# The first head's query/key preparation moved into the front stage, and two hidden tiles moved ahead of the last decoded weight piece

## The edit

The halves of the first head's query and key weights, its four projections for the first batch, their rotations, sums and upper and lower halves are issued in the front: the weight halves after the 18th of 24 hidden tiles, the projections between the last up product and the last chunk's down products, into the four gate and up banks, the rotations ahead of the last addition. The heads block skips these for the first unit. Buffers and semaphores for it now outlive the front (they are gathered in a class `QueryKeys`, which holds the same instructions as before). Two hidden tiles (`EARLY = 2`) are issued ahead of the last piece: on DVE after its 3rd and 5th of seven selections, on ACT and POOL ahead of its halves. The wait for the stored values moves from ACT to POOL.

```diff
+    def rotate(self, dve, m, ps):
+        mat, c = m % 2, m // 2
+        r = slice(c * CH, (c + 1) * CH)
+        dve.scalar_tensor_tensor(out=self.rot[:, 0, m % 2, :], in0=ps[:, :], scalar=self.bias[:, mat:mat + 1],
+                                 in1=self.cos[:, r], op0=ALU.add, op1=ALU.mult)
+        for a, b in ((0, 64), (64, 0)):
+            last = dve.scalar_tensor_tensor(
+                out=self.rot[b:b + 64, 1, m % 2, :], in0=ps[a:a + 64, :],
+                scalar=self.bias[a:a + 64, mat:mat + 1], in1=self.sin[a:a + 64, r],
+                op0=ALU.add, op1=ALU.mult)
+        last.then_inc(self.rot_done, 1)
 front_block, ACT:
-            off, cols = PIECES[-1]
-            act.wait_ge(sel_done, 7 * len(PIECES))
-            act.activation(w_hi[:, off:off + cols], ...)
             for n in range(done, NV):
                 values(n)
-            for c in range(G):
-                for i in range(IT):
-                    hidden(c, i)
+            for i in range(EARLY):
+                hidden(0, i)
+            upper_weights(len(PIECES) - 1)
+            for n in range(EARLY, G * IT):
+                hidden(n // IT, n % IT)
+                if n == 3 * IT - 1:
+                    act.wait_ge(sel_done, 7 * len(PIECES))
+                    first.weights_upper(act, 0)
+                    first.biases(act)
+            for m in range(4):
+                act.wait_ge(first.rotsum_done, m + 1)
+                first.upper(act, 0, m)
 front_block, POOL:
+            for i in range(EARLY):
+                hidden(0, i)
+            lower_weights(len(PIECES) - 1)
+            for n in range(EARLY, G * IT):
+                hidden(n // IT, n % IT)
+                if n == 3 * IT - 1:
+                    pool.wait_ge(sel_done, 7 * len(PIECES))
+                    first.weights_lower(pool, 0)
+            for c in range(2):
+                for m in (2 * c, 2 * c + 1):
+                    pool.wait_ge(first.rot_done, m + 1)
+                    first.rotation_sum(pool, m)
+                for m in (2 * c, 2 * c + 1):
+                    pool.wait_ge(first.qkhi_done, m + 1)
+                    first.lower(pool, 0, m)
 front_block, DVE:
                         n += 1
+                        if m == len(PIECES) - 1 and n - 7 * m in (3, 5):
+                            hidden(0, (n - 7 * m - 3) // 2)
+            def rotate(m):
+                dve.wait_ge(first.proj_done, m + 1)
...
+                if m >= 2:
+                    dve.wait_ge(first.qklo_done, m - 1)
+                first.rotate(dve, m, xtb[m])
+
+            for n in range(EARLY, G * IT):
+                hidden(n // IT, n % IT)
+                if n == G * IT - 1:
+                    dve.wait_ge(sel_done, 7 * len(PIECES))
+                    for m in range(4):
+                        rotate(m)
+                if n % IT == IT - 1:
+                    add_down(n // IT)
 front_block, PE, behind the gate and up products of a chunk:
+                if c == G - 1:
+                    pe.wait_ge(first.wlo_done, 1)
+                    for m in range(4):
+                        pe.wait_ge(h_done, G * IT - 1 if m in (0, 2) else G * IT)
+                        first.project(pe, 0, m, xtb[m])
                 wait(pe, acc_done, c)
                 for i in range(IT):
                     down_products(c, i)
 heads_block:
+        def prepared(w):
+            return isinstance(w.h, int) and 2 * w.h + w.o == 0
...
-                    if not w.exists():
+                    if not w.exists() or prepared(w):
                         return
```

More of the change, by code:

```diff
@@ L36 @@
 LUT = 16
+PIECE = IT * D // 4
+IDX = 2 * KT * INTER + IT * D
+DECODE = IDX + 2 * 4 * PIECE + 2 * (LUT // 2 - 1) * PIECE
+PREPARED = 2 * 2 * S + 4 * CH + 4 * KT * DH
 HID = 640
@@ L244, in lower, with halves_of, weights_upper, biases @@
                            ALU.subtract).then_inc(self.wil_done, 1)
-def front_block(nc, x, idx, lut, b_o, w_qkv, v_scr, ident_d, acc, xt_hi, xt_lo, ident, load_first_head):
+@dataclass
+class QueryKeys:
+    raw: object
+    cos: object
+    sin: object
+    xt_hi: object
+    xt_lo: object
+    halves: object
+    bias: object
+    rot: object
+    qk_hi: list
+    qk_lo: list
+    raw_in: object
+    tables_in: object
+    whi_done: object
+    wlo_done: object
+    proj_done: object
+    rot_done: object
+    rotsum_done: object
+    qkhi_done: object
+    qklo_done: object
+    MQKV = KT * DH
+    def halves_of(self, i):
+        return self.halves[:, i, :, :, :]
+    def weights_upper(self, act, n):
+        act.wait_ge(self.raw_in, n * 16 + 16)
+        act.activation(self.halves_of(0), self.raw[:, 0:2 * self.MQKV].rearrange(
+            "p (m k n) -> p m k n", m=2, k=KT), ACT.Copy).then_inc(self.whi_done, 1)
+    def biases(self, act):
+        act.activation(self.bias[:, :], self.raw[:, 3 * self.MQKV:RAW], ACT.Copy).then_inc(self.whi_done, 1)
+    def weights_lower(self, pool, n):
+        pool.wait_ge(self.whi_done, n * 2 + 1)
+        pool.tensor_tensor(self.halves_of(1),
+                           self.raw[:, 0:2 * self.MQKV].rearrange("p (m k n) -> p m k n", m=2, k=KT),
+                           self.halves_of(0).bitcast(F32), ALU.subtract).then_inc(self.wlo_done, 1)
+    def project(self, pe, batch, m, bank):
+        c = m // 2
+        w_hi, w_lo = self.halves_of(0), self.halves_of(1)
+        r = slice(batch * S + c * CH, batch * S + (c + 1) * CH)
+        split_products(pe, bank[:, :],
+                       [(w_hi[:, m % 2, kt, :], w_lo[:, m % 2, kt, :], self.xt_hi[:, kt, r], self.xt_lo[:, kt, r])
+                        for kt in range(KT)]).then_inc(self.proj_done, 1)
+    def rotate(self, dve, m, ps):
[9 more added lines that the diff above has]
+        last.then_inc(self.rot_done, 1)
+    def rotation_sum(self, pool, m):
+        a = self.rot[:, 0, m % 2, :]
+        pool.tensor_tensor(a, a, self.rot[:, 1, m % 2, :], ALU.add).then_inc(self.rotsum_done, 1)
+    def upper(self, act, batch, m):
+        c = m // 2
+        act.activation(self.qk_hi[batch][:, m % 2, c * CH:(c + 1) * CH], self.rot[:, 0, m % 2, :],
+                       ACT.Copy).then_inc(self.qkhi_done, 1)
+    def lower(self, pool, batch, m):
+        c = m // 2
+        r = slice(c * CH, (c + 1) * CH)
+        pool.tensor_tensor(self.qk_lo[batch][:, m % 2, r], self.rot[:, 0, m % 2, :],
+                           self.qk_hi[batch][:, m % 2, r].bitcast(F32), ALU.subtract).then_inc(self.qklo_done, 1)
@@ L250, in front_block @@
+def front_block(nc, x, idx, lut, b_o, w_qkv, v_scr, ident_d, acc, xt_hi, xt_lo, ident, load_first_head,
+                idx_sb, bit, cand, first):
     G = 4
@@ L266, in sem @@
             return ctx.enter_context(nc.semaphore(name))
+        sb("f_decode", [P, DECODE - PREPARED])
         stats = sb("f_stats", [P, T, 6])
@@ L348, in front_block @@
         ACT_CANDS = 6
+        EARLY = 2
         def bias_row(q):
@@ L451, in hidden @@
                 act.wait_ge(gate_done, c * IT + i + 1)
-                if c == 0 and i == 0:
-                    for k in range(4):
-                        act.wait_ge(v_stored[k], 16 * NV // 4)
                 if c or i >= 2:
@@ L462, in hidden, with upper_weights @@
                 act.activation(ht_hi[0:m, i, :], h32[0:m, i % 2, :], ACT.Copy).then_inc(hhi_done, 1)
+            def upper_weights(m):
+                off, cols = PIECES[m]
+                act.wait_ge(sel_done, 7 * (m + 1))
+                act.activation(w_hi[:, off:off + cols], candidate(m, 0, cols), ACT.Copy).then_inc(whi_done, 1)
             roots(0)
@@ L492, in _ @@
                 if m:
[L493 to L496, removed]
-            off, cols = PIECES[-1]
-            act.wait_ge(sel_done, 7 * len(PIECES))
-            act.activation(w_hi[:, off:off + cols], candidate(len(PIECES) - 1, 0, cols),
-                           ACT.Copy).then_inc(whi_done, 1)
+                    upper_weights(m - 1)
             for n in range(done, NV):
                 values(n)
-            for c in range(G):
-                for i in range(IT):
-                    hidden(c, i)
+            for i in range(EARLY):
[10 more added lines that the diff above has]
+                first.upper(act, 0, m)
         @block.gpsimd
@@ L523, in value_weights, with lower_weights @@
                                    ALU.subtract).then_inc(wvlo_done, 1)
+            def lower_weights(m):
+                off, cols = PIECES[m]
+                pool.wait_ge(whi_done, m + 1)
+                pool.tensor_tensor(w_lo[:, off:off + cols], candidate(m, 0, cols),
+                                   w_hi[:, off:off + cols].bitcast(F32), ALU.subtract).then_inc(wlo_done, 1)
             def hidden(c, i):
@@ L528, in hidden @@
                 pool.wait_ge(hhi_done, c * IT + i + 1)
+                if c == 0 and i == 0:
+                    for k in range(4):
+                        pool.wait_ge(v_stored[k], 16 * NV // 4)
```

(80 more changed lines are left out.)

7 lines of the change are left out of this document (removed).

## The program it belongs to

```python
xn = layernorm(x)
# attention: 16 heads of 128
q, k, v = (einsum("bpd,hde->bphe", xn, W) + b for W, b in three)
q, k = rotary(q, cos, sin), rotary(k, cos, sin)
scores = einsum("bqhd,bkhd->bhqk", q, k) / sqrt(128)
scores = where(causal, scores, 0)
m = max(abs(scores), -1)
a = sign(scores) * exp(abs(scores) - m)
a = a / (sum(abs(a), -1) + 1e-6)
attn = einsum("bqhd,hdm->bqm", einsum("bkhd,bhqk->bqhd", v, a), W_O) + b_O
# feed-forward: weights are looked up in a table of 16 values by index
gate, up = xn @ lut[gate_idx].T, xn @ lut[up_idx].T     # 256 -> 688
ffn = (silu(gate) * up) @ lut[down_idx].T               # 688 -> 256
x = x + attn + ffn
```

## The kernel as it stood

| what | value |
|---|---|
| median of 3 runs | 1230.92 us (1227.86 to 1235.57) |
| the profiled execution: time, span | 1232.51 us, 1230.8 us |
| PE busy | 1173.3 us (95%) |
| DVE, ACT, POOL busy | 972.3, 959.5, 931.3 us |

### One profiled run, no edit

One profiled execution on the slowest core, in us unless ns is written; L12 is line 12 of the kernel. 1 busy time (PEld: TensorE's weight loads), 2 busy tenths in 40 slices (PEclk: granted clock), 3 DMA queues, 4 the chain that ended last, 5 costly groups with the idle time before them and its releaser, 6 DMA issues. The chain is left out here.

```text
span 1230.8 us, 21042 instructions
## 1 busy us (share of the span) xinstructions
PE 1173.3 (95%) x6434; PEld 980.0 (80%) x6434; DVE 972.3 (79%) x2082; ACT 959.5 (78%) x2036; POOL 931.3 (76%) x941
## 2 busy tenths in 40 slices
PE   6999899869999999999999999999999999888998
PEld 4778788647888888888888888888888888766888
DVE  6777312267999999999999899999999999769765
ACT  3788522248999999999999999999999999974432
POOL 1544422379999999999999999999999999845321
PEclk9999999878999999999999999999999999998879
DMA  6454300103011010110101101011010100001001
GB/s 211 167 180 154 104 1 1 30 1 99 10 44 36 18 49 6 52 35 18 35 19 53 30 23 35 19 52 31 22 36 18 53 18 23 18 1 60 1 18 52
DMA packets 56205, 56.36 MB, mean 46 GB/s; under 512 B 2976, under 2 KB 44320, under 8 KB 56096
## 3 DMA queue, kind: packets, MB, share of 16 engines
q1 hardware_dynamic: 55280, 54.42, 13.9%
q10 hardware_dynamic: 816, 0.60, 0.2%
HBM read 36.14 MB, written 18.87 MB: 45 GB/s over the span
## 5 line engine op out<-in xcount | busy, mean ns | idle before, releaser
L1168 POOL TENSOR_TENSOR a_g<-a_g,a_e 128x128 f32<-128x128 f32 (+7 forms) x256 | 361.7, 1428 | 5.4 <-ACT a_e L1027 2.7
L1235 DVE CUSTOM_DVE_ANT_0 a_e<-a_scores,a_g 128x128 f32<-128x128 f32 (+7 forms) x256 | 189.9, 756 | 27.2 <-issue 13.5
L1264 DVE SCALAR_TENSOR_TENSOR l_rot<-a_bank,a_bias,a_sin 64x512 f32<-64x512 f32 x256 | 192.0, 750 | 3.7
L1027 ACT ACTIVATE a_e<-a_e,a_nmax 128x128 f32<-128x128 f32 (+7 forms) x256 | 192.2, 778 | 0.0
L1036 ACT ACTIVATE a_e<-a_g 128x128 f32<-128x128 f32 (+7 forms) x256 | 176.2, 688 | 13.6 <-POOL a_g L1168 13.1
L1403 PE MATMUL a_bank<-ident,a_g 128*128 128x128 f32 x1152 | 169.9, 275 | 9.2 <-POOL a_g L1168 4.0
L1018 ACT ACTIVATE a_g<-a_scores 128x128 f32<-128x128 f32 (+7 forms) x256 | 162.7, 651 | 17.7 <-PE a_scores L80 13.5
L1183 POOL TENSOR_TENSOR l_rot<-l_rot 128x512 f32<-128x512 f32 x128 | 165.2, 1290 | 11.8 <-DVE l_rot L1264 11.7
L1403 PEld LDWEIGHTS a_bank<-ident,a_g 128*128 128x128 f32 x1152 | 136.2, 141 | 23.5 <-POOL a_g L1168 8.4
L1318 DVE SCALAR_TENSOR_TENSOR acc<-a_bank,a_rec,acc 128x256 f32<-128x256 f32 x256 | 107.0, 478 | 28.0 <-PE a_bank L1446 28.0
L78 PE MATMUL a_bank<-xt_hi,a_w_hi 128*128 128x512 f32 x256 | 108.5, 424 | 7.8 <-DVE l_rot L1264 4.2
(11 more groups left out here) (246 smaller groups left out, 3362.7 us busy)
## 6 DMA issues: line engine op xcount, KB each, us to landing
v_scr<-f_v_out SPq DMA_DIRECT2D x64, 256.0 KB, 2.4
a_v<-v_scr SPq DMA_DIRECT2D x32, 512.0 KB, 4.6
a_raw<-in_w_qkv SPq DMA_DIRECT2D x16, 385.5 KB, 3.3
acc<-in_x SPq DMA_DIRECT2D x4, 512.0 KB, 7.1
a_raw_o<-in_w_o SPq DMA_DIRECT2D x16, 128.0 KB, 2.1
out<-acc SPq DMA_DIRECT2D x8, 256.0 KB, 2.1
f_raw_v<-in_w_qkv SPq DMA_DIRECT2D x3, 518.0 KB, 5.5
f_idx<-in_idx SPq DMA_DIRECT2D x2, 688.0 KB, 10.3
```

The source lines that it names most:

```text
L1027: act.activation(r, r, ACT.Exp, bias=nmax[:, w.batch, t:t + 1], scale=1.0).then_inc(exp_done, 1)
L1168: pool.tensor_tensor(a, a, e[:, t % 4, 0:(t + 1) * P], ALU.mult).then_inc(mult_done, 1)
L1235: dve.tensor_tensor_reduce(e[:, j % 4, 0:(j + 1) * P], scores[j % 2][:, score_columns(j)], g[:, j % 4, 0:(j + 1) * P], SCALE, 0.0, ALU.mul ...
L1264: last = dve.scalar_tensor_tensor(out=rot_b[b:b + 64, m % 2, :], in0=ps[a:a + 64, :], scalar=bias[a:a + 64, mat:mat + 1], in1=sin[a:a + 64 ...
```

## On the chip

Run time went down by 1.7%.

The changed kernel takes 1212.62 us (median of 4 runs, 1210.99 to 1214.12); the kernel before, with one more run beside it, 1232.08 us. The ratio is 0.9829, 95% interval 0.981 to 0.9848: 1.7% faster, 19.5 us.

What follows compares the result with a forecast made beforehand. The prediction took two short stretches where the matrix engine runs out of work as what matters: 12.5 us at the seam plus 3 us from early tiles, about 15.5 us, giving 1215.5 us, range 1209 to 1224.

Steps and rivals of the forecast that it cites:

- The price in the front: 24 matmuls, 5.5 us: In the front, ahead of the last down products: the moved projections' 24 matmuls, issued without a gap, cost 5.5 us.
- The end of the front 6.5 us later: End of the front: second rotation pair waits, last lower half about 1 us after the addition; 6.5 us later, near 242.6.
- Scoring starts at once, and the second batch's first rotation comes 12 to 13 us earlier at the seam: Between front and heads: first score near 243, nine us earlier; second batch's first rotation near 246, 12 to 13 us earlier.
- Two hidden tiles early, about 3 us: Before the last decoded piece: two hidden tiles go first, removing nearly all of PE's 3.31 us idle, about 3 us.
- From there the heads run as before: After the second batch's first rotation: heads unchanged, so the gain reaches the end; no further gain was counted.
- The two forecast stretches: Front-to-heads seam and gap before the last decoded piece, where PE runs out of work: 12.5 and 3 us gained.
- The way to the other side, the chain in series ahead of the barrier: Front's end: chain fully serial, down products wait, heads gain nothing; about 6 us more, 1237 us; no separate chance.
- The rival that it is mostly PE's clock: Seam, rival from the extra-matmul follow-up: gain mostly the clock no longer falling; 10 us or more, ratio 0.992 or less; no chance given.

## Afterwards

### Why the prediction was right

The time fell by 19.5 us, where 15.5 us were forecast; 1215.5 us was forecast and 1212.62 measured, inside the range. The main cause of the gain: the first head's projection, rotation and splitting no longer stand as a bare chain between the front and the first scores, but run largely beside the last down products. From the last hidden tile to the second batch's first rotation it takes 21.09 us in place of 32.39. With all of the new work in the front except that the four projections stood behind the down products, the kernel took 1220.8 us in place of 1212.62; with the moved preparation alone and no early tiles, 1215.34 us, against 1232.95 us before. Being in another block gave only part of the gain; for the rest the work had to be under PE's down products.

*The price in the front: 24 matmuls, 5.5 us.* Right. From the last hidden tile to the last addition it took 8.57 us before (226.35 to 234.92) and 14.17 us after (223.22 to 237.39): 5.6 us more.

*The end of the front 6.5 us later.* Nearly right: the last lower half ended 17.16 us after the last hidden tile (223.22 to 240.38), against 9.79 us to the end of the addition before, 7.4 us more. The forecast saw that the second pair of rotations waits for the first pair's lower halves; that wait was 2.76 us, and the last two lower halves ended 1.8 us after the addition, not 1.

*Scoring starts at once, and the second batch's first rotation comes 12 to 13 us earlier at the seam.* Right in the mechanism, a little too large: 11.3 us after the early tiles' part is taken off. The first score came 0.35 us after the last lower half. The second batch's first rotation then came 3.58 us after that score (240.73 to 244.31), where 3 us were forecast. The granted clock was 0.50 in these 3.58 us, after 3.39 us in which PE had no work; in the kernel with the moved preparation alone it was 0.62 in the same stretch, which took 2.96 us (244.61 to 247.57).

*Two hidden tiles early, about 3 us.* Right: 3.1 us at the last hidden tile, and the gap of 3.31 us is gone. ScalarE's table load for the first hidden tile (1.28 us in both timelines) lay behind the last decoded piece before and lies beside DVE's last selections now. The Trainium skill, page "ScalarE: Activation LUTs", section "What ACT_TABLE_LOAD costs", gives about 1283 ns for the load, which the trace bears out, and about 1380 ns of drain with it, which it doesn't show: before, the load began at 136.14, 0.02 us after the work ahead of it, and the first activation began at 137.43.

*From there the heads run as before.* This step failed, in the kernel's favour. The two forecast stretches gave 3.1 and 11.3 us, 14.4 in place of 15.5. The first two units then gained 2.1 us more, and the 29 units that follow another 2.6 us, though they issue the same instructions; 0.8 us was lost behind them. So the 18.4 us between the two spans hold 3.9 us that the sum took as nothing. The 2.6 us go with the place of the buffers: with the buffers alone moved and all work where it was, 29 units took 750.44 us in the trace, and 752.66 us with the old places in another kernel on the same chip. Its own time was 0.9987 of before (0.9972 to 1.0002), so the end-to-end share of it is not settled. Of the 2.1 us of the first two units, 1.85 are PE's clock: between the second batch's first rotation and the first unit's value halves, nine matmuls on which the chain waits start 0.43 us apart before (clock 0.50) and 0.23 us after, and the stretch takes 6.09 us in place of 7.94. It takes 6.09 to 6.10 us in all three kernels with the moved preparation and 7.94 to 7.95 us in all four without it. For the other 0.3 us no cause is shown.

*The way to the other side, the chain in series ahead of the barrier.* It did not come, since the projections stand ahead of the down products. Where they were put behind them, the first rotation waited 9.33 us for PE and the addition stood behind the rotations, at 245.46. Even so that kernel, which has the early tiles too, was faster than before (ratio 0.9895).

*The rival that it is mostly PE's clock.* With 77 extra matmuls in the seam of the kernel before, the clock was 0.83 and 1.00 where it had been 0.68 and 0.66, and the kernel gained 2.3 us (ratio 0.9981). The stretch from the last addition to the second batch's first rotation was 23.53 us against 23.82. So the clock isn't most of the gain. It is a part of it: the 1.85 us above, in a stretch where the extra products left the clock as low as before.

### What to carry to other kernels

A chain at a block boundary that passes from engine to engine can be hidden only beside work that doesn't need it: look for the last long run of matmuls whose helpers idle (here 8 us of down products with DVE and POOL waiting), and issue the chain's matmuls ahead of that run, not behind it. The price is then the matmuls' own time, and the tail is what the slowest helper still has to do after the run. When such a change moves buffers as well, run the kernel once with the buffers alone moved before giving the rest to the schedule.

### What the runs showed of the hardware

The pace of a stage that PE fills changed with the place of the buffers: 29 units took 752.42 to 752.66 us with the old places (three kernels) and 749.68 to 750.44 us with the new ones (four kernels), with the same instructions; what in the place does it was not shown. The output product's matmuls of 256 columns took 280 to 281 ns in one group and 278 to 279 ns in the other in two of its three products, and 306 to 307 against 304 ns in the first.

PE's clock fell and rose several times in the seam. Before, the granted clock was 0.68, 0.66, 0.66 and 0.69 in the four stretches of 10 us from 240 to 280 us. The timeline shows two levels inside them: matmuls of 512 columns that follow one another start 0.43 us apart from 239.9 to 246.1 us and from 253.3 to 266.4 us, and 0.23 us apart from 246.5 to 249.6 and from 267.1 to 268.5 us. The first fall came about 1.2 us after PE had taken up work again at 238.47, behind 3.59 us without any; the second came behind waits of 0.78 and 2.09 us; the last of these rises came at 266.8, after PE had worked without a gap since 261.16. So the 9.10 busy us of PE from 260 to 270 are for the most part work at the lower level, where the same matmul takes longer. What a low clock cost depended on where the chain waits for PE. Between the second batch's first rotation and the first unit's value halves it was 1.85 us. In the 23.82 us ahead of that stretch a better clock gave back 0.3 us; with the early tiles alone the whole first projection ran at the lower level, and the first rotation came 6.58 us after the last addition in place of 5.67.

The Trainium skill, page "TensorE: Matmul & The Clock Gate", section "What's actually happening", says that the clock has two levels, 1.2 and 2.4 GHz. The runs agree as far as they show it: the matmuls start 0.43 or 0.23 us apart, the granted clock was 1.00 from 140 to 150 us before, and in the kernel with the projections behind the down products 0.50 from 240 to 250 us, where PE did 2 matmuls. The values in between are averages over stretches with both levels in them.
